# A four-layer attention and expert network on one core: second-pass products two tiles ahead in TensorE's order everywhere, the causal mask on TensorE, the experts' steps spread over slots

## The chip, the cores and the metric

One core of a Trainium2 chip runs the whole program in one launch. The metric is the time of one execution on the device in microseconds (us), smaller is better. The engines named below are TensorE (PE, with PEld for its weight loads), VectorE (DVE), ScalarE (ACT), GpSimd (POOL) and SyncE (SP, which here only issues DMAs). The two versions compute the same function.

## The reference

The input x has 4 sequences of 1024 tokens and 128 features. Four attention sublayers and four expert sublayers follow each other, each with a residual:

```python
x = x + attn_a0(layernorm(x));  x = x + moe0(layernorm(x))   # causal softmax attention
x = x + attn_b0(layernorm(x));  x = x + moe0(layernorm(x))   # full attention, scores * decay mask
x = x + attn_a1(layernorm(x));  x = x + moe1(layernorm(x))   # 68 offsets back, scores + bias, gated
x = x + attn_b1(layernorm(x));  x = x + moe1(layernorm(x))   # causal, rotary positions
# each attention, 16 heads of 8:  softmax(q @ k.T * 8**-0.5 [* mask | + bias]) @ v
# moe0: 8 experts, top 2:  gelu(x @ w_in[e] + b) @ w_out[e] + b2, weighted by the router
# moe1: silu(x @ w1[e]) @ w2[e], weighted, plus a shared gated expert silu(g) * u @ down
```

The layers are called causal, decay, sparse and rope below, after their attention.

## The kernel before

**Steps and units.** Attention works in 64 steps, 16 per layer: one step is one sequence b and a group g of four heads. A step holds units; a unit is one block of 128 keys against 512 queries, for four heads, so four tiles. A step has 12 units (48 tiles) in the causal, sparse and rope layers, where a unit on the diagonal holds fewer queries (512, 384, 256 or 128 columns), and 16 units (64 tiles of 512) in the decay layer. For each tile k of step n the engines do, in their own written order, one slot of a common schedule.

**Two passes.** The softmax needs each row's maximum first. The first pass (`first_scores`, line 705 with the mask in line 708) computes the scores of the next step, n+1, in banks of a ring of three; DVE takes the maxima (`maxima`, line 1411 plain, line 1420 together with the table of decays or biases). At the end the maxima are negated, turned on PE (`turn_maxima`), copied (`copy_row`) and stored by DMA as one more row of the query operand QA (`store_row`). The second pass (`second_scores`, line 746, or line 742 for the far tiles of the decay layer) writes scores minus maximum into one of three score banks, so tile k may be written only when the exponential of tile k-3 has been taken. Then, on near tiles, DVE multiplies or adds the table (line 1672); in the decay layer PE adds the maximum row afterwards (`lower_scores`, line 760); in the sparse layer the fourth head of a unit gets its bias from three matmuls instead (line 752 of the profile). ACT takes the exponential into Ex (line 1387), which has room for two units. In the causal and rope layers POOL clears what lies above the diagonal in Ex once per diagonal unit (line 1820). `values` (line 729, fp32) multiplies a whole unit with V and accumulates.

**Order on PE.** In slot k of the causal, sparse and rope layers PE issues `second_scores` of tile k itself; in the decay layer that of tile k+2 (`early = LAG`). Behind it come the first-pass products due in this slot, some more as `ahead` finds room in the ring, `lower_scores` of tile k, in the last slot of a unit (x == 3) `values` of the unit before, and then side slots. The values of a step's last unit come behind its last slot. The matmuls of the two passes use 63 or 64 rows of the array; `HEADS` and `FIRST_HEADS` are ordered so that neighbours use opposite halves.

**Side slots.** All other work (projections, layer norms, routing, experts) is cut into slots that `advance` spreads over the tiles, in the same order on each engine. An expert takes four slots on every engine. For each: PE `w_up` product (line 860), ACT copies it to xh and makes the argument in poly (lines 1347, 1348, or 1353, 1354), in the first two layers DVE's polynomial (1621) and ACT's tanh (1340), then POOL adds one (1766), multiplies by xh (1769) and by the token weights (1779), and PE multiplies by `w_down` (line 878). POOL does its three operations in one slot, or in two.

## Time and profile before

| | |
|---|---|
| median of 2 runs | 6493.16 us (6493.03 to 6493.3) |
| the profiled execution | 6508.31 us, of which the profile's span is 6506.6 us |
| mean granted TensorE clock | 0.697 |
| first exponential of the causal, decay, sparse, rope layer | about 279, 1473, 3523, 5350 us |

The profile's page gives for each engine the busy time, and the granted TensorE clock in tenths of full speed (full is 2.4 GHz, the other level 1.2 GHz). Rows of waits say who ended an engine's idle time. PE's busy time counts each matmul to its modelled end, and overlapping ones once. Idle time of PEld means little, since loads run ahead of matmuls; idle time of PE itself is what counts below.

### The profile page before, as it was taken

The numbers are of one execution on the slowest core, as the hardware profiler recorded it, in microseconds if no ns is written. First come the engines' busy times: TensorE is split into PE (matmuls) and PEld (weight loads), VectorE is DVE, ScalarE is ACT, GpSimd is POOL, SyncE is SP. The second block draws the span as 40 slices with busy tenths as digits, with TensorE's granted clock in tenths as the row PEclk, the third lists the DMA queues.
The fourth block names the chain that finished last, engine by engine and source line by source line (L and its number), as shares of the span: only waits on it lengthen the run. The fifth ranks groups of instructions, "written<-read, shape, count | busy, mean of one in ns | idle before, by whom it ended". The sixth has DMA issues, their size and how long they took to land. (4 is left out here: it accounts for less than half of the span.)

```text
span 6506.6 us, 62271 instructions
## 1 busy us (share of the span) xinstructions
PE 4741.1 (73%) x19709; PEld 1463.2 (22%) x19709; DVE 3045.4 (47%) x7956; ACT 2254.6 (35%) x4554; POOL 1563.4 (24%) x1317
## 2 busy tenths in 40 slices
PE   0597877877777767767767766667667677888995
PEld 0122222321211112111212212212212122323332
DVE  2454544455565555555544444443443444445440
ACT  0243444433433324333333323223222223444452
POOL 0113433331220002101201201203113123533445
PEclk9766666666865667767766666667666667778887
DMA  6211212131122121111211111112121112121111
GB/s 180 72 42 46 65 38 68 49 86 53 45 69 57 30 54 47 55 48 51 55 43 36 35 42 37 43 47 58 42 54 30 44 41 56 48 59 51 49 38 45
DMA packets 205171, 342.87 MB, mean 53 GB/s; under 512 B 37238, under 2 KB 108422, under 8 KB 204828
## 3 DMA queue, kind: packets, MB, share of 16 engines
q1 hardware_dynamic: 195040, 306.91, 17.4%
q10 hardware_dynamic: 9804, 31.98, 1.7%
q8 instruction: 159, 2.61, 0.2%
q14 instruction: 168, 1.38, 0.1%
HBM read 284.44 MB, written 85.65 MB: 57 GB/s over the span
## 5 line engine op out<-in xcount | busy, mean ns | idle before, releaser
L1387 ACT ACTIVATE Ex<-bank 128x512 f32<-128x512 f32 (+3 forms) x3328 | 1647.1, 525 | 3178.8 <-PE bank L760 980.6
L705 PE MATMUL bank<-KA,QA 63*128 63x512 bf16 (+3 forms) x3328 | 1293.0, 450 | 889.7 <-DVE mx L1420 582.8
L1420 DVE CUSTOM_DVE_ANT_0 waste<-bank,tab_m 128x512 bf16<-128x512 f32 (+3 forms) x1792 | 1070.2, 627 | 611.4 <-PE bank L705 610.1
L746 PE MATMUL bank<-QA,KA 64*128 64x512 bf16 (+4 forms) x2816 | 1063.0, 426 | 171.4 <-ACT Ex L1387 149.3
L1672 DVE TENSOR_TENSOR bank<-bank,tab_e 128x512 f32<-128x512 f32 (+1 forms) x1088 | 666.6, 625 | 1038.8 <-PE bank L746 929.4
L1411 DVE TENSOR_REDUCE mx<-bank 128x1 f32<-128x512 f32 (+3 forms) x1536 | 801.1, 553 | 657.1 <-PE bank L708 500.3
L729 PE MATMUL bank<-Ex,V_sb 128*9 128x512 f32 (+3 forms) x6656 | 1031.9, 704 | 21.9 <-POOL Ex L1820 11.2
L1766 POOL TENSOR_SCALAR common<-common 128x512 f32<-128x512 f32 x272 | 404.8, 1488 | 1886.6 <-ACT common L1340 1341.0
L705 PEld LDWEIGHTS bank<-KA,QA 63*128 63x128 bf16 x3328 | 289.3, 98 | 1650.8 <-DVE mx L1420 973.6
L746 PEld LDWEIGHTS bank<-QA,KA 64*128 64x128 bf16 (+1 forms) x2816 | 235.9, 98 | 1124.1 <-issue 554.2
L878 PE MATMUL bank<-w_down,common 128*128 128x128 f32 x2176 | 414.4, 349 | 50.3 <-POOL common L1779 50.0
L860 PE MATMUL bank<-xT,w_up 128*128 128x512 f32 x576 | 413.6, 808 | 32.9 <-DVE mx L1420 31.4
L742 PE MATMUL bank<-QF,KF 97*128 97x512 bf16 x512 | 269.0, 526 | 210.7 <-ACT Ex L1387 210.4
L1820 POOL TENSOR_SCALAR_AFFINE_SELECT Ex<-Ex 128x512 f32<-128x512 f32 x256 | 165.4, 646 | 968.0 <-ACT Ex L1387 967.9
L878 PEld LDWEIGHTS bank<-w_down,common 128*128 128x128 f32 x2176 | 356.5, 248 | 175.4 <-issue 92.2
L1779 POOL TENSOR_TENSOR common<-common 128x512 f32<-128x512 f32 x272 | 357.7, 1315 | 25.0 <-DMA common<-wt_d 6.6
L1769 POOL TENSOR_TENSOR common<-common 128x512 f32<-128x512 f32 x272 | 349.1, 1284 | 22.8
L760 PE MATMUL bank<-QA,pick 64*128 64x512 bf16 x512 | 263.6, 515 | 76.4 <-DVE bank L1672 76.4
L708 PE MATMUL bank<-tri,ident_b 128*128 128x128 bf16 x1024 | 260.9, 255 | 0.0
L793 PE MATMUL bank<-xT,w 128*128 128x512 f32 x160 | 139.5, 970 | 122.7 <-issue 115.4
L1621 DVE SCALAR_TENSOR_TENSOR common<-common 128x512 f32<-128x512 f32 x128 | 118.7, 928 | 205.9 <-ACT common L1348 205.0
L752 PE MATMUL bank<-tab_m,ident_b 128*128 128x512 bf16 (+3 forms) x576 | 194.1, 466 | 0.0
(145 smaller groups left out, 2721.1 us busy)
## 6 DMA issues: line engine op xcount, KB each, us to landing
common<-wt_d SPq DMA_DIRECT2D x272, 256.0 KB, 3.3
q_d<-split SPq DMA_DIRECT2D x192, 96.0 KB, 1.9
k_d<-split SPq DMA_DIRECT2D x192, 96.0 KB, 1.9
tab_e<-decay_t SPq DMA_DIRECT2D x32, 512.0 KB, 5.3
tab_m<-decayb_t SPq DMA_DIRECT2D x32, 480.0 KB, 5.7
QA<-q_d SPq DMA_DIRECT2D x128, 96.0 KB
KA<-k_d SPq DMA_DIRECT2D x128, 96.0 KB
KF<-k_d SPq DMA_DIRECT2D x192, 64.0 KB, 3.2
```

Source lines behind the costliest of these rows:

```text
L705: ins = nc.tensor.matmul(dst[:, 0:width], QA[n % 3][rows, hd % 2, i * P:(i + 1) * P], KA[n % 3][rows, hd % 2, m * CH:m * CH + width], star ...
L729: ins = nc.tensor.matmul(bank[O_BANK][32 * hd:32 * hd + VW, q0:CH], V_sb[:, b, g, j, hd * VW:(hd + 1) * VW], Ex[:, (U0[n] + u) % 2, hd, 0: ...
L746: ins = nc.tensor.matmul(dst, KA[n % 3][rows, hd % 2, j * P:(j + 1) * P], QA[n % 3][rows, hd % 2, I * CH + q0:(I + 1) * CH], start=True, s ...
L860: nc.tensor.matmul(dst, w_up[:, e, :], xT[:, c * CH:(c + 1) * CH], start=True, stop=True).then_inc(up_made.sem, 1)
L878: ins = nc.tensor.matmul(bank[Y_BANK][:, k * P:(k + 1) * P], h[item % 2][:, k * P:(k + 1) * P], w_down[:, e, :], start=bool(first and shar ...
L1387: nc.scalar.activation(Ex[:, (U0[n] + u) % 2, hd, 0:CH - q0], score_bank(n, u, x)[:, 0:CH - q0], ACT.Exp).then_inc(exped.sem, 1)
L1411: nc.vector.tensor_reduce(mx[:, hd, i, m:m + 1], src, AX.X, ALU.max).then_inc(m_taken.sem, 1)
L1420: nc.vector.tensor_tensor_reduce(out=waste[:, s % 2, 0:width], in0=src, in1=tab_m[:, e % 2, c0:c0 + width], scale=1.0, scalar=NEG * 1e8, o ...
L1672: nc.vector.tensor_tensor(s, s, tab_e[:, hd, c0:c0 + CH - q0], ALU.mult if p.full else ALU.add).then_inc(biased.sem, 1)
L1766: nc.gpsimd.tensor_scalar(poly[q % 2], poly[q % 2], 1.0, None, ALU.add).then_inc(ex_raised.sem, 1)
L1769: nc.gpsimd.tensor_tensor(h[item % 2], poly[q % 2], xh[q % 2], ALU.mult).then_inc(ex_gated.sem, 1)
L1779: nc.gpsimd.tensor_tensor(h[item % 2], h[item % 2], Wb[item % 3], ALU.mult).then_inc(ex_weighted.sem, 1)
```

## The change

`second_scores` now runs two tiles ahead in all layers. `values` of the unit before stand in the slot x == 2, and those of a step's last unit in the third slot of the next step, with ACT's copy and SP's store moved behind them. `ahead` stands at the end of the slot, behind `lower_scores` and `values`, and only uses a bank whose maximum belongs to an earlier slot (`>=` for `>`). The first pass of the next step ends one unit sooner (`UM`). The causal mask of the second pass is a 128x128 matmul of PE behind each diagonal tile; POOL's clearing and the waits for it are gone. In the experts, each engine has one operation per slot: ACT copies in slot 0 and makes the argument from xh (no longer from the bank) in slot 1, DVE follows in slot 2, ACT's tanh in slot 3, POOL's three operations in three slots behind (from slot 4, or 2 in the last two layers), `w_down` in slot 10 in all layers. The windows of the side jobs start 0.2 of a step later.

```diff
-        self.UM = self.U - (1 if self.full else 2)
+        self.UM = self.U - (2 if self.full else 3)
...
-                return 6 if ffns[l]["shared"] else 10
+                return 10
...
-                        if u in p.diagonal:
-                            pe.wait_ge(*masked(D0[n] + p.diagonal.index(u) + 1))
...
+                        if u in p.diagonal:
+                            ins = nc.tensor.matmul(dst[:, 0:P], tri[:], ident_b[:], start=False, stop=True, skip_group_check=True)
...
-                            if ring_time[-len(RING)] > now[0]:
+                            if ring_time[-len(RING)] >= now[0]:
...
-                    LAG = 2
+                    LAG, VALUES_AT = 2, 2
...
-                        early = LAG if p.full else 0
-                        for k in range(early):
+                        for k in range(LAG):
                             second_scores(n, *units[k])
...
-                            if k + early < len(units):
-                                second_scores(n, *units[k + early])
+                            if k + LAG < len(units):
+                                second_scores(n, *units[k + LAG])
...
                             if more:
                                 first_scores(n + 1, range(issued, taken_by(n, k)))
-                                issued = ahead(n, k, max(issued, taken_by(n, k)))
+                                issued = max(issued, taken_by(n, k))
                             if p.full and not p.far[u]:
                                 lower_scores(n, u, x)
-                            if x == GH - 1:
+                            if x == VALUES_AT:
                                 if u > 0:
                                     values(n, u - 1)
-                                if more and u == p.UM:
+                                elif n > 0:
+                                    values(n - 1, PLAN[n - 1].U - 1)
+                            if more:
+                                issued = ahead(n, k, issued)
+                                if x == GH - 1 and u == p.UM:
                                     turn_maxima(n + 1)
                             now[0] += 1
                             for i in range(advance[K0[n] + k]):
                                 next(slots)
-                        values(n, p.U - 1)
+                    values(N - 1, PLAN[N - 1].U - 1)
...
-                            sp.wait_ge(*summed(U0[n - 2]))
+                            sp.wait_ge(*scores(S0[n - 2]))
+                            sp.wait_ge(*lowered(L0[n - 2]))
...
+                            if u == 1 and x == 0 and n > 0:
+                                store_output(n - 1, 1)
...
-                            if s % 4 == 0 and 1 <= q <= 2 * NU and not shared:
-
-                                act.wait_ge(*ex_poly(up - polys_skipped(l)))
-                                nc.scalar.activation(poly[(q - 1) % 2], poly[(q - 1) % 2], ACT.Tanh, scale=GELU_C).then_inc(ex_tanh.sem, 1)
-                            if s % 4 == 0 and q < 2 * NU:
+                            if q < 2 * NU and s % 4 == 0:
                                 src = bank[ring_bank["up", l, b, q]]
                                 act.wait_ge(*up_made(up + 1))
                                 act.wait_ge(*ex_gated(max(0, up - 1)))
                                 if not shared:
                                     act.wait_ge(*half_made(l + 1))
-                                    nc.scalar.activation(xh[q % 2], src, ACT.Identity, bias=b_half[:, q % NU:q % NU + 1], scale=0.5)
-                                    nc.scalar.activation(poly[q % 2], src, ACT.Square, bias=b_half[:, q % NU:q % NU + 1],
+                                    nc.scalar.activation(xh[q % 2], src, ACT.Identity, bias=b_half[:, q % NU:q % NU + 1],
                                                          scale=0.5).then_inc(up_taken.sem, 1)
                                 elif q % NU == NU - 1:
                                     nc.scalar.activation(xh[q % 2], src, ACT.Copy).then_inc(up_taken.sem, 1)
                                 else:
-                                    nc.scalar.activation(xh[q % 2], src, ACT.Copy, scale=0.5)
-                                    nc.scalar.activation(poly[q % 2], src, ACT.Tanh, scale=0.5).then_inc(up_taken.sem, 1)
+                                    nc.scalar.activation(xh[q % 2], src, ACT.Copy, scale=0.5).then_inc(up_taken.sem, 1)
+                            if q < 2 * NU and s % 4 == 1 and not (shared and q % NU == NU - 1):
+                                act.wait_ge(*up_taken(up + 1))
+                                nc.scalar.activation(poly[q % 2], xh[q % 2], ACT.Tanh if shared else ACT.Square).then_inc(ex_arg.sem, 1)
+                            if q < 2 * NU and s % 4 == 3 and not shared:
+                                act.wait_ge(*ex_poly(up + 1 - polys_skipped(l)))
+                                nc.scalar.activation(poly[q % 2], poly[q % 2], ACT.Tanh, scale=GELU_C).then_inc(ex_tanh.sem, 1)
...
+                                    if u == 0 and n > 0:
+                                        copy_output(n - 1, 1)
...
-                            if s % 4 == 1 and q < 2 * ups(l) and not ffns[l]["shared"]:
-                                v.wait_ge(*up_taken(Q0[l] + 2 * ups(l) * b + q + 1))
+                            if s % 4 == 2 and q < 2 * ups(l) and not ffns[l]["shared"]:
+                                v.wait_ge(*ex_arg(Q0[l] + 2 * ups(l) * b + q + 1))
...
+                        def raise_tanh(q):
+                            e, up, item = place_of(q)
+                            if shared and e == NU - 1:
+                                return
+                            if shared:
+                                pool.wait_ge(*ex_arg(args_before(l) + 2 * (NU - 1) * b + q - q // NU + 1))
+                            else:
+                                pool.wait_ge(*ex_tanh(up + 1 - polys_skipped(l)))
+                            nc.gpsimd.tensor_scalar(poly[q % 2], poly[q % 2], 1.0, None, ALU.add).then_inc(ex_raised.sem, 1)
+                            raised[0] += 1
...
+                        late = 2 if shared else 4
                         for s in range(len(phase_costs("experts", l))):
-                            q = s // 4
-                            if shared:
-                                if s % 4 == 1 and q < 2 * NU:
-                                    gate(q)
-                                if s % 4 == 3 and q < 2 * NU:
-                                    weigh(q)
-                            else:
-                                if s % 4 == 1 and 1 <= q <= 2 * NU:
-                                    gate(q - 1)
-                                    weigh(q - 1)
+                            for step, then in enumerate((raise_tanh, gate, weigh)):
+                                q, r = divmod(s - late - step, 4)
+                                if r == 0 and 0 <= q < 2 * NU:
+                                    then(q)
...
-                        p = PLAN[n]
-                        for u in range(p.U):
-                            for x in range(GH):
-                                if x == GH - 1 and u in p.diagonal:
-                                    pool.wait_ge(*exped(S0[n] + (u + 1) * GH))
-                                    tile = Ex[:, (U0[n] + u) % 2, :, 0:P]
-                                    nc.gpsimd.affine_select(out=tile, in_=tile, compare_op=ALU.is_ge, fill=0.0, base=0,
-                                                            pattern=[[0, GH], [1, P]], channel_multiplier=-1).then_inc(masked.sem, 1)
-                                for i in range(advance[K0[n] + u * GH + x]):
-                                    next(slots)
+                        for k in range(PLAN[n].U * GH):
+                            for i in range(advance[K0[n] + k]):
+                                next(slots)
```

On PE in step 34 (sparse layer), between the values of two units, before. KA,QA is the first pass, QA,KA the second.

```order
L746 MATMUL bank<-QA,KA 128x512
L705 MATMUL bank<-KA,QA 128x256 x2
L746 MATMUL bank<-QA,KA 128x512
L705 MATMUL bank<-KA,QA 128x512 x2
L746 MATMUL bank<-QA,KA 128x512
L705 MATMUL bank<-KA,QA 128x512 x2
L746 MATMUL bank<-QA,KA 128x512
L752 MATMUL bank<-tab_m,ident_b 128x512 x3
L729 MATMUL bank<-Ex,V_sb 9x512 x4
```

The same place in the changed kernel.

```order
L746 MATMUL bank<-QA,KA 128x512
L707 MATMUL bank<-KA,QA 128x256 x2
L746 MATMUL bank<-QA,KA 128x512
L707 MATMUL bank<-KA,QA 128x512 x3
L746 MATMUL bank<-QA,KA 128x512
L754 MATMUL bank<-tab_m,ident_b 128x512 x3
L707 MATMUL bank<-KA,QA 128x512
L746 MATMUL bank<-QA,KA 128x384
L729 MATMUL bank<-Ex,V_sb 9x512 x4
```

The products of the second pass stand two tiles earlier: the first ones of the next, 384 wide unit are already in the row ahead of the values.

On PE in step 21 (decay layer), four near tiles, before. QA,pick is `lower_scores`, QF,KF a far tile of the second pass.

```order
L746 MATMUL bank<-QA,KA 128x512
L760 MATMUL bank<-QA,pick 128x512
L746 MATMUL bank<-QA,KA 128x512
L705 MATMUL bank<-KA,QA 128x512
L760 MATMUL bank<-QA,pick 128x512
L742 MATMUL bank<-QF,KF 128x512
L760 MATMUL bank<-QA,pick 128x512
L742 MATMUL bank<-QF,KF 128x512
L705 MATMUL bank<-KA,QA 128x512
L760 MATMUL bank<-QA,pick 128x512
L729 MATMUL bank<-Ex,V_sb 9x512 x4
```

The same four tiles in the changed kernel.

```order
L746 MATMUL bank<-QA,KA 128x512
L762 MATMUL bank<-QA,pick 128x512
L707 MATMUL bank<-KA,QA 128x512 x2
L746 MATMUL bank<-QA,KA 128x512
L762 MATMUL bank<-QA,pick 128x512
L742 MATMUL bank<-QF,KF 128x512
L762 MATMUL bank<-QA,pick 128x512
L729 MATMUL bank<-Ex,V_sb 9x512 x4
L707 MATMUL bank<-KA,QA 128x512
L742 MATMUL bank<-QF,KF 128x512
L762 MATMUL bank<-QA,pick 128x512
```

First-pass products that stood between a tile's second product and its lowering now stand behind the lowering, and the values come one tile sooner.

On PE in step 54 (rope layer), diagonal tiles 384 wide, before (tri,ident_b is the mask of the first pass).

```order
L746 MATMUL bank<-QA,KA 128x384
L705 MATMUL bank<-KA,QA 128x384
L708 MATMUL bank<-tri,ident_b 128x128
L705 MATMUL bank<-KA,QA 128x384
L708 MATMUL bank<-tri,ident_b 128x128
L746 MATMUL bank<-QA,KA 128x384
L705 MATMUL bank<-KA,QA 128x384
L708 MATMUL bank<-tri,ident_b 128x128
```

The same tiles in the changed kernel.

```order
L746 MATMUL bank<-QA,KA 128x384
L749 MATMUL bank<-ident_b,tri 128x128
L707 MATMUL bank<-KA,QA 128x384
L710 MATMUL bank<-tri,ident_b 128x128
L746 MATMUL bank<-QA,KA 128x384
L749 MATMUL bank<-ident_b,tri 128x128
L707 MATMUL bank<-KA,QA 128x384
L710 MATMUL bank<-tri,ident_b 128x128
```

Each diagonal tile of the second pass now has a mask matmul of its own; there are 1024 such tiles in the program.

## Rows read from the trace of the kernel before

**Rows 1.** Windows: stretch, its length, then busy of each engine, granted clock, DMA.

```profile
279.00:1472.00 1193.00, 968.37 (x4426) 324.02 (x4426) 581.99 (x1308) 502.51 (x1082) 392.39 (x361) 0.69 0.21 56
1473.00:3523.00 2050.00, 1524.29 (x5468) 358.35 (x5468) 1100.98 (x2946) 718.85 (x1289) 273.48 (x202) 0.67 0.18 50
3523.00:5350.00 1827.00, 1237.42 (x4810) 392.70 (x4810) 806.66 (x2471) 517.67 (x1067) 344.90 (x262) 0.64 0.15 42
5350.00:6507.00 1157.00, 951.01 (x4839) 365.78 (x4838) 467.34 (x1063) 492.37 (x1080) 534.74 (x474) 0.79 0.18 49
```

**Rows 2.** Waits of PE in the sparse layer: us in total, times, longest.

```profile
PE bank L705 <- DVE mx L1420: 450.5, 329, 12.6
```

**Rows 3.** Waits of DVE in the sparse layer.

```profile
DVE bank L1672 <- PE bank L746: 805.1, 402, 7.0
```

**Rows 4.** Timeline of step 34: start, us, engine, line; [idle before <-releaser].

```profile
3787.40 0.95 PE L705 MATMUL bank<-KA,QA 63*128 63x512 bf16 x2 [1.12 <-DVE mx L1420]
...
3788.14 0.63 PE L746 MATMUL bank<-QA,KA 64*128 64x512 bf16 x1
3788.81 0.70 DVE L1672 TENSOR_TENSOR bank<-bank,tab_e 128x512 f32<-128x512 f32 x1 [1.13 <-PE bank L746]
...
3790.51 0.61 PE L746 MATMUL bank<-QA,KA 64*128 64x512 bf16 x1
```

**Rows 5.** Waits of PE in the decay layer.

```profile
PE bank L742 <- ACT Ex L1387: 208.0, 282, 1.7
PE bank L705 <- DVE mx L1420: 116.0, 115, 22.3
PE bank L746 <- ACT Ex L1387: 97.0, 123, 1.5
```

**Rows 6.** Timeline of step 21, near tiles.

```profile
2145.62 0.63 PE L705 MATMUL bank<-KA,QA 63*128 63x512 bf16 x1
...
2146.04 0.63 PE L760 MATMUL bank<-QA,pick 64*128 64x512 bf16 x1
...
2146.77 0.60 ACT L1387 ACTIVATE Ex<-bank 128x512 f32<-128x512 f32 x1 [5.33 <-PE bank L760]
...
2147.42 0.60 PE L746 MATMUL bank<-QA,KA 63*128 63x512 bf16 x1 [0.75 <-ACT Ex L1387]
...
2148.49 0.60 ACT L1387 ACTIVATE Ex<-bank 128x512 f32<-128x512 f32 x1 [1.12 <-PE bank L760]
```

**Rows 7.** Timeline, start of step 21.

```profile
2089.24 0.39 PE L746 MATMUL bank<-QA,KA 63*128 63x512 bf16 x1 [2.44 <-DMA QA<-nrow]
```

**Rows 8.** Waits of PE in the causal layer.

```profile
PE bank L705 <- DVE mx L1411: 110.8, 72, 12.4
```

**Rows 9.** Timeline of PE, causal layer, first-pass masks at the lower clock.

```profile
610.89 0.29 PE L708 MATMUL bank<-tri,ident_b 128*128 128x128 bf16 x1
611.11 0.29 PE L705 MATMUL bank<-KA,QA 63*128 63x128 bf16 x1
```

**Rows 10.** Timeline of PE, rope layer, at the full clock.

```profile
5877.78 0.23 PE L708 MATMUL bank<-tri,ident_b 128*128 128x128 bf16 x1
5877.94 0.52 PE L705 MATMUL bank<-KA,QA 63*128 63x512 bf16 x2
5878.17 0.38 PE L746 MATMUL bank<-QA,KA 64*128 64x512 bf16 x1
5878.40 0.39 PE L705 MATMUL bank<-KA,QA 63*128 63x512 bf16 x1
5878.40 0.39 PE L746 MATMUL bank<-QA,KA 64*128 64x512 bf16 x1
```

**Rows 11.** The page: POOL's clearing, count, busy and mean, idle before it.

```profile
L1820 POOL TENSOR_SCALAR_AFFINE_SELECT Ex<-Ex 128x512 f32<-128x512 f32 x256 | 165.4, 646 | 968.0 <-ACT Ex L1387 967.9
```

**Rows 12.** Windows: rope steps 54 and 55; decay step 20.

```profile
5815.30:5924.50 109.20, 101.39 (x605) 40.83 (x607) 51.16 (x100) 61.10 (x133) 75.65 (x66) 0.95 0.20 54
...
1986.00:2101.00 115.00, 91.05 (x291) 14.11 (x290) 62.41 (x166) 37.51 (x67) 0.00 (x0) 0.59 0.08 21
```

46 lines of the change are left out of this document (20 added, 26 removed).

## Prediction

> **What bounds the kernel now.** I read the windows by layer first [rows 1]. In each of the four PE is the busiest engine, so it is the engine to watch, but it is not full. Its busy share is 968/1193 = 81% in the causal layer, 74% in the decay layer, 68% in the sparse layer and 82% in the rope layer (the last row also holds the tail with the last experts). The four rows leave PE idle for 225, 526, 590 and 206 us, together 1547 us. A gain in time comes out of these, or out of PE's clock, which stood at 0.69, 0.67, 0.64 and 0.79.
>
> Then I ask, layer by layer, whom PE waits for.
>
> In the sparse layer it is DVE: 450.5 us before first-pass products, which need a ring bank whose maximum is not yet taken [rows 2]. But DVE itself waits 805 us for the second-pass product of the tile whose bias it is to add [rows 3]. Each waits for the other. The timeline shows the circle [rows 4]: PE waits 1.12 us for a maximum, issues first-pass products, then at 3788.14 the next second-pass product; only at 3788.81 can DVE add the bias, having idled 1.13 us; the next second-pass product comes at 3790.51, 2.37 us after the last. DVE has 0.6 us of bias and 0.7 us of maximum to do per wide tile.
>
> In the decay layer, where the second pass is two tiles ahead already, PE waits 208 + 97 us for ACT, in 405 waits of about 0.75 us, and 116 us for DVE [rows 5]. There the circle is another [rows 6]: the lowering of tile k is issued at 2146.04, behind a first-pass product of 2145.62; ACT's exponential starts at 2146.77 and lasts 0.60 us; the product that reuses a bank waits 0.75 us for it, until 2147.42.
>
> In the causal layer PE waits for DVE for 111 us [rows 8] and for the rest in small pieces; the rope layer has the same code and the same busy share. With four fifths busy, they are the nearest to PE-bound.
>
> **The change, term by term, at the granted clock of before.** All terms are against the profiled span of 6506.6 us.
>
> 1. *Two tiles ahead in the sparse layer.* When DVE comes to the bias of tile k, its product has been there for two slots. DVE goes from maximum to bias without a stop, the ring is freed about 1.1 us sooner in each wide slot, and PE's 450.5 us [rows 2] shrink, with some 60 us of like waits behind other forms of the maximum and before expert products. What remains are slots in which several narrow first-pass products share three ring banks. I take three quarters of the 510, **-385 us**. Ends: -205 (if only the bias stops wait, and the exponential takes their place, see rival B) and -510 (all).
>
> 2. *Decay layer, order in the slot.* The lead is unchanged, but the first-pass products that `ahead` issues stood ahead of the lowering, and now stand behind it, where PE would otherwise wait for the exponential. One such product is 0.4 us of PE (2145.62 to 2146.04, [rows 6]). If 60% of the 405 waits get one, that is 243 x 0.42 = 102 us. The strict condition on the ring takes perhaps 43 of the 116 us for DVE [rows 5]. **-145 us**, ends -50 and -250.
>
> 3. *Step ends.* Values of the last unit no longer stand between two steps, and the row of maxima is stored a unit sooner. At the start of step 21 PE idled 2.44 us for that row's DMA [rows 7], with a tail of exponentials before. I take 3 us for 16 decay steps and 1 us for about 32 others: **-80 us**, ends -30 and -150.
>
> 4. *The mask on PE.* 1024 matmuls of 128 columns over the whole array, in PE's order. The like instruction of the first pass takes 0.22 us to the next one's start at the lower clock (610.89 to 611.11, [rows 9]) and 0.16 us at the full clock (5877.78 to 5877.94, [rows 10]); the mean of 0.19 gives 195 us. It also separates products on opposite halves of the array that started together, as the two at 5878.40 [rows 10]; the pair before them, at 5878.17, did not. Counted over the two layers, 466 of 1538 second-pass products, 30%, have a partner that starts within 0.02 us. A broken pair costs the columns of one product, 0.23 us for 512 at the full clock and 0.42 at the lower [rows 10, 6], so about 0.2 us for the mean of 320: 1024 x 0.3 x 0.2 = 61 us. **+256 us.** Ends: 1024 x 0.16 x 0.8 = +133, if a fifth falls where PE is idle, and 1024 x 0.22 + 1024 x 0.21 = +440, if every tile loses a partner.
>
> 5. *POOL's clearing* goes, 165 us of POOL [rows 11]. On POOL the experts' operations stood behind it, and it stood waiting for ACT for 968 us; PE hardly waited for it, so that alone is worth about 10 us. Expert copies free their ring bank one ACT operation sooner (some 30 us of small PE waits), `w_down` waits less for POOL (some 15 us), and the strict ring condition and freer banks take 25 of the 111 us for DVE in the causal layer [rows 8] and 20 in the rope layer. **-100 us**, ends 0 and -200. The steps of an expert now take ten slots before `w_down` instead of six in the last two layers; at the very end, where nothing else runs, POOL's three operations in a row still set the pace, so I cost that at 0 (cover: POOL; without it a slot or two, 5 us). The wider spacing of the windows is costed at 0 too.
>
> New waits: `values` of a step's first unit (slot 6) need the bank of the last output, which ACT copies in slot 3; behind PE's wait stand its first-pass and lowering products, but three slots, 3 us or more, lie between. SP stores that output behind the loads of step n+2, which by then wait for nothing but products already issued; ACT's next copy is two units or more away. I cost both at 0; were ACT late there, it would be 0.6 us in each of 63 steps.
>
> Sum: -385 - 145 - 80 + 256 - 100 = -454 us, so 6053 us. By layer: sparse about 1400, decay 1850, causal and rope together some 50 us longer or equal.
>
> **The clock.** The same products take 0.60 us at the lower and 0.39 us at the full level [rows 6, 10], a factor of about 1.6. Stretches in which PE is busier have more of the full level: rope steps 54 and 55, 93% busy, had 0.95, decay step 20, 79% busy, 0.59 [rows 12]. With 1237 us of work in about 1440, the sparse layer would be at 86%. I take +0.10 of granted clock there (to 0.74), +0.06 in the decay layer and +0.03 in the others. A granted clock g means a share f = 2g - 1 at full level, and a rate of f + (1 - f)/1.6. Sparse: 0.73 to 0.805, 9% of 1237 = -115 us. Decay: 0.75 to 0.80, 6% of 1524 = 86, of which half counts, as ACT and DVE are in its circle: -43. Causal and rope: 2.7% of 2175 = -59. Together **-215 us**.
>
> That makes 6506.6 - 454 - 215 = 5838; the execution is 1.7 us longer than its span, and the median lies 15 us below it, so **5825 us**, 10% less than before.
>
> **Rivals.**
>
> *No help from the clock* (25%). It has stayed near 0.6 at 79% busy before [rows 12]. Then 6040 us, 5950 to 6200 with the bounds of the terms.
>
> *B: the exponential takes DVE's place* (12%). `second_scores` of tile k+2 may only be issued when tile k-1's exponential is done, and that comes after its bias. In the decay layer just this wait costs 305 us [rows 5]. If the sparse layer's wide slots go from 2.4 to the decay layer's 1.7 to 1.9 us (2146.77 to 2148.49, [rows 6]), some 20 such slots in each of 16 steps give 0.6 x 20 x 16 = 190 us. With -100 for the decay layer, -60 and -100 for terms 3 and 5 and +256 for the mask the sum is -194: 6300 us, and 6480 if the mask is at its upper end. Against it: in the sparse layer nothing of PE stands between bias and exponential.
>
> *C: the full clock nearly throughout* (7%). Rope steps 54 and 55 had 0.95 when packed [rows 12]. At that clock the four layers' PE work is 772 + 1191 + 938 + 832 = 3733 us by the rates above, with 204 us of masks, some 930 us of idle time left and 279 us before the first exponential: 5150 us. The Trainium skill (TensorE: Matmul & The Clock Gate, section "Why this matters for your kernels") says to keep long idle gaps out between bursts of matmuls, and the clock then stays at its upper level; by that rule, applied to layers without long gaps, C would be the likeliest. The trace of the decay step does not agree: gaps of 0.75 us and a granted clock of 0.59.
>
> *D, slower: the mask on a full engine* (4%). The causal and rope layers are PE-bound, each lost pair is paid in full, and term 4 is +440; the lead yields less than that if DVE's stops in the sparse layer move to the ring instead of going. It turns slower when terms 1, 2, 3, 5 and the clock together stay under 256 to 440 us. With -250: about 6680 us.
>
> **Chances.** Forecast 50% (its own range 5650 to 5950), no clock 25%, B 12%, C 7%, D 4%, the rest unnamed. The range from 5480 to 6230 leaves out B, D, and most of C. Two per cent, 130 us, is about what a measurement of this kernel can tell from no change. Faster by more than that (below 6363): all but D and the upper part of B, 0.88. Within it 0.09, slower 0.03.
>
> **What would show it.** In the sparse layer, DVE's wait for the second product, 805 us, near zero, and PE's wait for the maxima below 150 us; its steps from 114 to about 80 us. In the decay layer, PE's waits for ACT at about 200 us instead of 305, steps of some 113 us. In the causal layer, PE busy above 90%, the step no shorter than before by more than 2 us, and masks in second pass at 0.16 to 0.22 us from start to start. The granted clock at 0.75 or more over the span. Wrong would be the forecast if the sparse layer kept over 1600 us, if exponentials became the thing that PE waits for there, or if the causal layer grew by over 100 us.

## The result, and the profile after

The changed kernel takes 6175.93 us (6172.78 to 6179.08, 2 runs) against 6493.16 us: 0.9504 [0.947 to 0.9537], 4.9% less time. The forecast was 5825 us. Executions of one kernel differ by up to 1.4% (the kernel before took 6460 to 6549 us in the comparisons below). The profiled execution has a span of 6177.3 us, 329 us less than before. The page of the changed kernel, its span, PE's busy time, the granted clock in 40 slices, and two of DVE's lines (busy, mean ns, idle before):

```profile
span 6177.3 us, 63775 instructions
PE 4972.6 (80%) x20685; PEld 1592.7 (26%) x20733; DVE 3017.8 (49%) x7956; ACT 2185.4 (35%) x4554; POOL 1386.6 (22%) x1061
...
PEclk9655657556576555667667678787888778687687
...
L1430 DVE CUSTOM_DVE_ANT_0 waste<-bank,tab_m 128x512 bf16<-128x512 f32 (+3 forms) x1792 | 1083.5, 629 | 983.8 <-PE bank L707 980.5
...
L1682 DVE TENSOR_TENSOR bank<-bank,tab_e 128x512 f32<-128x512 f32 (+1 forms) x1088 | 662.3, 623 | 176.2 <-PE bank L746 122.5
```

The windows by layer, to be read against [rows 1] (length, busy of PE, PEld, DVE, ACT, POOL, granted clock, DMA share, GB/s; the last one also holds the tail). Like those of before, they start some 11 us behind the layers' first exponentials, which stand at 269.7, 1607.8, 3636.5 and 4860.0 us; in the kernel before they stand at 267.8, 1461.6, 3512.3 and 5339.3 us, and not at the 279, 1473, 3523 and 5350 of its table. The lengths of the layers are not touched by this.

```profile
281.00:1619.00 1338.00, 1220.35 (x4918) 415.89 (x4917) 573.19 (x1300) 487.99 (x1072) 296.21 (x229) 0.61 0.18 48
1619.00:3647.00 2028.00, 1552.67 (x5470) 362.24 (x5472) 1089.55 (x2953) 701.19 (x1295) 265.37 (x203) 0.66 0.19 52
3647.00:4871.00 1224.00, 969.49 (x4726) 331.22 (x4769) 792.99 (x2470) 487.10 (x1065) 337.61 (x256) 0.81 0.22 62
4871.00:6178.00 1307.00, 1167.09 (x5403) 459.65 (x5402) 474.45 (x1068) 486.32 (x1088) 470.66 (x357) 0.76 0.16 44
```

The change acts differently in each of the four layers. Measured from first exponential to first exponential (in the rope layer to the last one, so without the tail), and with the clock of just that stretch:

| layer | before, us / clock | after | difference | forecast, with its clock |
|---|---|---|---|---|
| causal | 1194 / .69 | 1338 / .61 | +144 | some +115 with rope |
| decay | 2051 / .67 | 2029 / .66 | -22 | some -240 |
| sparse | 1827 / .64 | 1223 / .81 | -604 | some -540 |
| rope | 1031 / .80 | 1187 / .77 | +156 | with causal |

In the **sparse layer** the circle between PE and DVE is gone, and PE's wait for exponentials, 13.9 us before, has become its longest. PE's waits there, and DVE's, to be read against [rows 2] (450.5) and [rows 3] (805.1):

```profile
PE bank L746 <- ACT Ex L1395: 150.8, 178, 5.4
...
PE bank L707 <- DVE mx L1430: 19.3, 38, 4.8
```

```profile
DVE bank L1682 <- PE bank L746: 97.2, 94, 3.7
```

The timeline of a wide stretch (start, duration, engine, line) answers to [rows 4]. The product of 4100.42 is that of the tile behind the one whose bias is added at 4102.01; DVE comes to that bias straight from its last maximum, with no idle time in the row. What PE waits for is now an exponential:

```profile
4100.42 0.39 PE L746 MATMUL bank<-QA,KA 64*128 64x512 bf16 x1 [1.08 <-ACT Ex L1395]
...
4101.40 0.69 DVE L1430 CUSTOM_DVE_ANT_0 waste<-bank,tab_m 128x512 bf16<-128x512 f32 x1
...
4102.01 0.70 DVE L1682 TENSOR_TENSOR bank<-bank,tab_e 128x512 f32<-128x512 f32 x1
```

In the **decay layer** PE waits for ACT hardly less than in [rows 5] (180.4 + 89.0 = 269.4 us, before 305), and the wait that leads the list is one that the prediction had not listed: the lowering waits for DVE's bias. Before (first line), it did so in 18 waits, now in 121.

```profile
PE bank L760 <- DVE bank L1672: 70.6, 18, 21.1
...
PE bank L762 <- DVE bank L1682: 190.3, 121, 6.1
PE bank L742 <- ACT Ex L1395: 180.4, 246, 16.0
PE bank L746 <- ACT Ex L1395: 89.0, 122, 10.4
```

One such stretch, against [rows 6]. The `values` of slot x == 2 (L729) stand ahead of the lowering of slot 3, so that lowering comes at 2338.06, 2.9 us after the last; ACT has then been idle for 2.30 us, and DVE 2.56 us for a first-pass product that also stands behind:

```profile
2335.16 0.60 PE L762 MATMUL bank<-QA,pick 64*128 64x512 bf16 x1
...
2335.70 1.89 PE L729 MATMUL bank<-Ex,V_sb 128*9 128x512 f32 x8
...
2338.06 0.60 PE L762 MATMUL bank<-QA,pick 64*128 64x512 bf16 x1
...
2338.70 0.60 ACT L1395 ACTIVATE Ex<-bank 128x512 f32<-128x512 f32 x1 [2.30 <-PE bank L762]
2338.85 0.69 DVE L1430 CUSTOM_DVE_ANT_0 waste<-bank,tab_m 128x512 bf16<-128x512 f32 x1 [2.56 <-PE bank L707]
```

In the **causal layer** PE's waits for maxima went from 110.8 us [rows 8] to 12.4, those for exponentials from 31.9 to 73.4, but PE's busy time grew from 968 to 1220 us, more than that. It is 91% busy at a lower clock than when it was 81% busy; some 85 us of the busy time are the lower clock's own (an estimate, worked out at the end).

```profile
PE bank L746 <- ACT Ex L1395: 73.4, 83, 3.8
PE bank L707 <- DVE mx L1421: 12.4, 7, 5.5
```

PE's timeline in rope step 54, at the full clock, against [rows 10]. Between two second-pass products there is now a mask, and nothing starts together:

```profile
5429.59 0.39 PE L746 MATMUL bank<-QA,KA 64*128 64x512 bf16 x1
5429.91 0.23 PE L749 MATMUL bank<-ident_b,tri 128*128 128x128 bf16 x1
5430.07 0.39 PE L746 MATMUL bank<-QA,KA 64*128 64x512 bf16 x1
5430.39 0.23 PE L749 MATMUL bank<-ident_b,tri 128*128 128x128 bf16 x1
5430.55 0.23 PE L707 MATMUL bank<-KA,QA 63*128 63x128 bf16 x1
5430.71 0.23 PE L710 MATMUL bank<-tri,ident_b 128*128 128x128 bf16 x1
5430.87 0.28 PE L707 MATMUL bank<-KA,QA 63*128 63x256 bf16 x1
```

From one start to the next on PE, idle time left out, the 1024 masks take 198 us in all (0.16 us at the full, 0.22 at the lower clock). Of the 1534 second-pass products of the two layers that the trace records, 189 share their start with a neighbour on either side (under 0.02 us apart); before it was 719 of 1537.

### The profile page after: what moved, and what is told of

The parts are those of the page before. It is cut to its first block and busy times, and to the rows that moved or that the text cites. A ratio compares the mean times of both kernels' runs of the same rounds, so it can differ in the third digit from the quotient of the medians.

```text
span 6177.3 us, 63775 instructions
## 1 busy us (share of the span) xinstructions
PE 4972.6 (80%) x20685; PEld 1592.7 (26%) x20733; DVE 3017.8 (49%) x7956; ACT 2185.4 (35%) x4554; POOL 1386.6 (22%) x1061
## 5 line engine op out<-in xcount | busy, mean ns | idle before, releaser
L1395 ACT ACTIVATE Ex<-bank 128x512 f32<-128x512 f32 (+3 forms) x3328 | 1617.6, 525 | 2269.3 <-PE bank L762 1087.3
L746 PE MATMUL bank<-QA,KA 64*128 64x512 bf16 (+4 forms) x2816 | 1069.8, 420 | 368.8 <-ACT Ex L1395 361.8
L707 PE MATMUL bank<-KA,QA 63*128 63x512 bf16 (+3 forms) x3328 | 1192.8, 438 | 81.1 <-DVE mx L1430 26.1
L729 PE MATMUL bank<-Ex,V_sb 128*9 128x512 f32 (+3 forms) x6656 | 1092.9, 741 | 0.1
L746 PEld LDWEIGHTS bank<-QA,KA 64*128 64x128 bf16 (+1 forms) x2816 | 254.8, 98 | 1161.8 <-ACT Ex L1395 713.1
L707 PEld LDWEIGHTS bank<-KA,QA 63*128 63x128 bf16 x3328 | 266.4, 98 | 1020.3 <-issue 473.6
L762 PE MATMUL bank<-QA,pick 64*128 64x512 bf16 x512 | 265.2, 518 | 195.1 <-DVE bank L1682 194.5
L880 PE MATMUL bank<-w_down,common 128*128 128x128 f32 x2176 | 393.3, 336 | 32.7 <-POOL common L1794 32.7
L742 PE MATMUL bank<-QF,KF 97*128 97x512 bf16 x512 | 268.8, 531 | 181.8 <-ACT Ex L1395 180.4
L1786 POOL TENSOR_TENSOR common<-common 128x512 f32<-128x512 f32 x272 | 344.2, 1266 | 155.8 <-PE bank L880 139.6
L880 PEld LDWEIGHTS bank<-w_down,common 128*128 128x128 f32 x2176 | 338.2, 237 | 134.0 <-issue 82.1
L1794 POOL TENSOR_TENSOR common<-common 128x512 f32<-128x512 f32 x272 | 344.3, 1266 | 21.5 <-DMA common<-wt_d 0.2
L749 PE MATMUL bank<-ident_b,tri 128*128 128x128 bf16 x1024 | 266.6, 260 | 0.0
L1356 ACT ACTIVATE common<-bank 128x512 f32<-128x512 f32 x144 | 86.0, 597 | 395.7 <-PE bank L862 369.9
```

What stands on the lines that cost most here:

```text
L707: ins = nc.tensor.matmul(dst[:, 0:width], QA[n % 3][rows, hd % 2, i * P:(i + 1) * P], KA[n % 3][rows, hd % 2, m * CH:m * CH + width], star ...
L729: ins = nc.tensor.matmul(bank[O_BANK][32 * hd:32 * hd + VW, q0:CH], V_sb[:, b, g, j, hd * VW:(hd + 1) * VW], Ex[:, (U0[n] + u) % 2, hd, 0: ...
L746: ins = nc.tensor.matmul(dst, KA[n % 3][rows, hd % 2, j * P:(j + 1) * P], QA[n % 3][rows, hd % 2, I * CH + q0:(I + 1) * CH], start=True, s ...
L880: ins = nc.tensor.matmul(bank[Y_BANK][:, k * P:(k + 1) * P], h[item % 2][:, k * P:(k + 1) * P], w_down[:, e, :], start=bool(first and shar ...
L1395: nc.scalar.activation(Ex[:, (U0[n] + u) % 2, hd, 0:CH - q0], score_bank(n, u, x)[:, 0:CH - q0], ACT.Exp).then_inc(exped.sem, 1)
L1786: nc.gpsimd.tensor_tensor(h[item % 2], poly[q % 2], xh[q % 2], ALU.mult).then_inc(ex_gated.sem, 1)
```

## The experiments

Each was compared with the kernel before on its own chip, in three rounds; the ratio is to that kernel. Layer times are read as in the table above, from one profiled execution of each kernel. They are good to some 60 us in the causal layer: values_last below changes nothing there, and yet its causal layer took 1279 us at a clock of .67, against 1338 at .61. The rope layer is the same in both (1187 us, .77).

### The mask

**undo_mask**: the changed kernel with POOL's clearing again.

```diff
-                        if u in p.diagonal:
-                            ins = nc.tensor.matmul(dst[:, 0:P], tri[:], ident_b[:], start=False, ...)
+                        if u in p.diagonal:      # in values
+                            pe.wait_ge(*masked(D0[n] + p.diagonal.index(u) + 1))
...                                              # and POOL's affine_select back in its queue
```

> The changed kernel with the causal mask of the second pass on POOL again (no mask matmul behind the 1024 diagonal tiles). Theory M (the mask): in the causal and rope layers the mask matmuls take 198 us of PE by their own start-to-start times, the second-pass products went from 331 to 497 us because their partners on the other half of the array were lost, and the granted clock fell from 0.69 to 0.61 in the causal layer because PE is busy with short full-array instructions. Without the mask the causal layer falls from 1338 us to 1150 or less, the rope layer from 1187 to about 1000, the whole to 5800 to 5880 us, and the clock of the causal layer returns to 0.68 or more. Rival L (the lead and the later ahead broke the pairs and cost the clock, the mask costs only its own 198 us and some of it falls where PE idled): causal 1260, rope 1110, the whole about 6020 us, fewer than 200 pairs in the causal layer and its clock still near 0.62.

5763.46 us, 0.8878 [0.8821 to 0.8935]. Theory M held, with some 40 us more than it said. The mask on PE costs 412 us, more than the whole change gained. Causal and rope layer in the windows:

```profile
284.00:1384.00 1100.00, 918.55 (x4403) 310.75 (x4399) 576.45 (x1295) 479.05 (x1071) 383.45 (x355) 0.74 0.22 58
...
4629.00:5750.00 1121.00, 943.89 (x4878) 371.93 (x4870) 465.93 (x1064) 481.12 (x1085) 546.09 (x482) 0.83 0.18 51
```

By layer it is 238 us in the causal and 186 us in the rope layer. PE has 302 us less of busy time in the first; the masks' own slots there are 105 us. Second-pass products that share a start are 559.

**before_mask**: the kernel before, with its mask on PE and nothing else changed.

> The kernel before with one part of the change: the causal mask of the second pass as a PE matmul behind each of the 1024 diagonal tiles, and no clearing by POOL. Theory M: the price is that of the change, own time 0.16 to 0.22 us each (198 us), partners lost (about 80 us in each of the two layers), and a lower clock; the causal layer goes from 1194 to about 1400 us, the rope layer from 1031 to about 1200, the whole to 6850 to 6900 us; pairs in the causal layer fall from 284 to below 150. Rival I (in the kernel before, PE idles for 222 and 136 us in these layers and part of the mask falls there): 6650 to 6750 us.

6816.71 us, 1.048 [1.0414 to 1.0546]: some 310 us slower (causal +160, rope +110), at a clock of .63 instead of .69 and .78 instead of .80. Alone, this part makes the kernel slower, if by less than theory M had it (6850 to 6900 us).

**mask_behind**: the same 1024 masks, each held back until behind the next first-pass product, where one follows in the slot (611 tiles).

```diff
                         if u in p.diagonal:
-                            ins = nc.tensor.matmul(dst[:, 0:P], tri[:], ident_b[:], start=False, ...)
+                            pending.append(dst)
+                            return
...
                             nc.tensor.matmul(..., start=True, stop=True)      # in first_scores
+                            mask_scores()
```

> The changed kernel, with the mask matmul held back behind the next first-pass product where one follows in the slot (611 of the 1024 diagonal tiles), so that the two products on opposite halves of the array stand side by side again. The number of matmuls is the same. Theory P (lost partners are a good part of the mask's 424 us): second-pass products take about 100 us less in both layers together, and with the clock that follows the whole falls to 5980 to 6080 us. Rival S (the mask costs by its own slots and the weight loads of the whole array, which stay): within 40 us of 6176.

5860.36 us, 0.9009 [0.8943 to 0.9074]: 316 of the 412 us are back with not one instruction fewer, more than the 96 to 196 us that theory P expected. Its timeline at the same place as above (L754 second product, L704 mask, L714 first product, L718 its mask):

```profile
5206.81 0.39 PE L754 MATMUL bank<-QA,KA 64*128 64x512 bf16 x1
5207.04 0.22 PE L714 MATMUL bank<-KA,QA 63*128 63x128 bf16 x1
5207.19 0.23 PE L704 MATMUL bank<-ident_b,tri 128*128 128x128 bf16 x1
5207.26 0.22 PE L718 MATMUL bank<-tri,ident_b 128*128 128x128 bf16 x1
5207.41 0.28 PE L714 MATMUL bank<-KA,QA 63*128 63x256 bf16 x1
```

The same four instructions take 5430.87 - 5430.07 = 0.80 us in the changed kernel and 5207.41 - 5206.81 = 0.60 us here: the next product starts 0.23 us after the second-pass product instead of 0.32 for a mask, and the second of two masks follows the first after 0.07 us instead of 0.16. Nothing shares a start in these rows: what is saved here are changes between half-height products (63 or 64 rows of the array) and full-height masks (all 128), of which there are two fewer. Over both layers 375 second-pass products share their start, against 189, which at the prediction's 0.2 us is some 40 us. The granted clock is back too, 0.71 and 0.86 in its windows, and by the estimate at the end the clock is the larger part, some 200 us:

```profile
286.00:1466.00 1180.00, 1034.66 (x4914) 356.47 (x4906) 568.68 (x1298) 486.27 (x1071) 296.11 (x229) 0.71 0.21 54
...
4699.00:5847.00 1148.00, 991.24 (x5389) 399.78 (x5388) 467.24 (x1066) 485.85 (x1088) 470.18 (x357) 0.86 0.19 51
```

**mask_twice**: the changed kernel with each mask issued twice.

```diff
+                            nc.tensor.matmul(dst[:, 0:P], tri[:], ident_b[:], start=False, stop=False, ...)
                             ins = nc.tensor.matmul(dst[:, 0:P], tri[:], ident_b[:], start=False, stop=True, ...)
```

> The changed kernel with each second-pass mask matmul issued twice in a row (the exponentials of masked places stay 0). It adds 1024 matmuls of the same form in 512 of each of the causal and rope layers' places and parts no pair of products that is not parted already. Theory slots (the price of the mask is the time of its own instruction): the mask's slots in the changed kernel are 198 us in all, so about +200 us, 6375 us. Theory pairs (most of the price is the parted pairs and what follows from them): only the short slot is added, as in the run with the mask held behind, where it was 0.127 to 0.163 us: at most +150 us, and more likely half of that, 6230 to 6320 us, with the second products' slots (268 and 229 us) unchanged. Theory clock (full-height matmuls by themselves lower the granted clock in these layers): more than +300 us and a granted clock below 0.60 in the causal layer.

6150.04 us (6129.37 to 6207.22), 0.945 [0.9396 to 0.9504]: 1024 more matmuls cost nothing that can be measured, less than any of the three theories said. At the lower clock:

```profile
5402.56 0.29 PE L746 MATMUL bank<-QA,KA 64*128 64x128 bf16 x1 [0.31 <-ACT Ex L1396]
5402.78 0.29 PE L749 MATMUL bank<-ident_b,tri 128*128 128x128 bf16 x1
5402.86 0.31 PE L750 MATMUL bank<-ident_b,tri 128*128 128x128 bf16 x1
5403.10 1.47 PE L729 MATMUL bank<-Ex,V_sb 128*9 128x384 f32 x8
```

A mask in front of another takes 0.07 to 0.08 us; the one with a product of the other form behind it 0.15 (rope layer) to 0.25 (causal layer). The added slots are 75 us in the trace, and the granted clock of the two layers (.63 and .81 against .61 and .77) was higher, which hides some 60 us of them by the estimate at the end. So a mask beside another costs about 0.07 us, a fraction of the 0.4 us (412/1024) that a mask costs where it stands; the rest lies in what is on either side of it, and in the clock.

The Trainium skill (TensorE: Matmul & The Clock Gate, section "Why this matters for your kernels") says that small products in different row groups run at the same time, starting a few ns apart. The trace agrees for the products that share a start (719 of 1537 before). With a matmul over all rows between two of them, they do not share it.

### The lead

**before_lead**: the kernel before with the lead in the sparse layer too, and nothing else.

```diff
-                        early = LAG if p.full else 0
+                        early = LAG if p.full or p.adds else 0
```

> The kernel before with one part of the change: second_scores two tiles ahead in the sparse layer too (the decay layer has it already), all else as before. Theory L: the lead alone takes DVE's 805 us of waits away there; the sparse layer falls from 1827 to about 1300 us, its clock rises from 0.64 to about 0.78, the whole to about 5970 us. Rival E (ahead's strict condition, the deferred values and the spread experts are needed as well): the sparse layer stays above 1450 us, the whole above 6120.

5988.38 us, 0.9214 [0.915 to 0.9279]: this one line is 7.9%, some 510 us, more than the whole change. All of it is in the sparse layer (1827 to 1314 us, clock .64 to .78), where DVE's wait for the second product is 123.5 us instead of 805.1. What remains there, PE's wait for maxima, 162.3 us, is down to 19.3 in the changed kernel. The waits for the exponential are already there:

```profile
PE bank L705 <- DVE mx L1420: 162.3, 116, 16.2
PE bank L746 <- ACT Ex L1387: 83.4, 113, 1.7
```

**lead_all**: the same in all layers (`early = LAG`).

> The kernel before with second_scores two tiles ahead in all layers, nothing else changed. Against the lead in the sparse layer alone (5988 us): where PE is nearly full it has little to gain from a lead; causal 1130 to 1180 us, rope 990 to 1030, the whole 5920 to 5990 us. Rival (ACT's wait for the second product, 471 us in the causal layer before, is on the path there as well): causal below 1080, the whole below 5880.

6112.0 us, 0.9385 [0.9324 to 0.9446], 124 us more than before_lead. In the causal (+62) and rope layer (+76), where DVE adds no bias to the second product, two tiles of lead gain nothing; 535 second-pass products share their start instead of 716, at a clock of .67 and .80 instead of .71 and .82. Both the expectation (5920 to 5990 us) and its rival (below 5880) missed this. Whether the lead costs in these two layers of the changed kernel too, no run tells; best_b below has it, and there 748 products share their start.

### The decay layer

**undo_ahead**: the changed kernel with `ahead` at its old place and its old condition. **ahead_loose** changes only the condition, **ahead_place** only the place.

```diff
-                                issued = max(issued, taken_by(n, k))
+                                issued = ahead(n, k, max(issued, taken_by(n, k)))   # place
...
-                            if ring_time[-len(RING)] >= now[0]:
+                            if ring_time[-len(RING)] > now[0]:                      # condition
```

> The changed kernel with ahead in its old place (behind the first-pass products due, ahead of lowering and values) and with its old condition on the ring, in all layers. Theory A: PE's wait at the lowering for DVE's bias (190 us) falls below 90 us as DVE gets its first-pass products earlier, the decay layer falls to about 1950 us; the sparse layer gains or loses less than 40. Theory V: the lowering stands behind first-pass products again, decay 2040 to 2100 us. In the sparse layer the loose condition brings back some of PE's waits for DVE (from 19 us to 80 or more), sparse 1260 to 1300 us.

> The changed kernel with only the ring condition of ahead as before (> for >=): PE may again issue a first-pass product into a bank whose maximum belongs to the same slot. The place of ahead stays at the slot's end. Theory C (the strict condition starves DVE of first-pass products, and so delays its biases): most of what the old ahead gained comes back, 5900 to 5980 us, PE's wait at the lowering falls from 190 to below 60 us. Theory Pl (the place counts): 6120 us or more.

> The changed kernel with only the place of ahead as before (ahead of lowering and values), the strict condition kept. Theory C: 6080 to 6200 us. Theory Pl: 5920 to 6000 us, the decay layer at about 1900.

| run | us | ratio to before | decay layer, us | PE waits there: L762 for DVE | for ACT |
|---|---|---|---|---|---|
| changed | 6175.93 | 0.9504 | 2029 | 190.3 | 269.4 |
| undo_ahead | 5913.87 | 0.9092 [0.9016, 0.9168] | 1867 | 25.3 | 308.2 |
| ahead_loose | 5817.0 | 0.8935 [0.8885, 0.8985] | 1848 | 85.9 | 272.4 |
| ahead_place | 6019.87 | 0.9241 [0.9193, 0.929] | 1909 | 65.4 | 321.0 |

The decay layer of undo_ahead fell further than the expected 1950 us, and its sparse layer is 1179 us, where 1260 to 1300 was expected. ahead_loose came out below the 5900 us of theory C, ahead_place between its two theories. The rows for ahead_loose:

```profile
PE bank L742 <- ACT Ex L1395: 175.3, 251, 14.3
PE bank L746 <- ACT Ex L1395: 97.1, 106, 9.7
PE bank L762 <- DVE bank L1682: 85.9, 63, 5.5
```

The strict condition is what costs: 359 us in the whole. In the decay layer it is 181 us. There it holds first-pass products back a slot, DVE waits for them (767.1 us, in ahead_loose 533.0, before 546.7), its biases come later, and the lowering waits for those. The profiled execution of ahead_loose is also shorter by 109 us in the causal, 41 in the sparse and 43 in the rope layer, and its clock is higher, .69 in the causal and .80 in the rope layer, with every mask where it was. The new place does save waits for ACT, but 36 to 52 us of them. With the strict condition it costs 156 us in the whole, with the old one it gives 97, of which the profiled executions show little in the decay layer (19 us).

**values_last**: in the decay layer `values` at x == 3 again.

```diff
-                            if x == VALUES_AT:
+                            if x == (GH - 1 if p.full else VALUES_AT):
```

> The changed kernel, with the values of the unit before in the last slot (x == 3) again in the decay layer only. Theory V: in the decay layer the values, 1.9 us of PE at the lower clock, now stand ahead of the lowering of the fourth near tile, and ACT idles 2.3 us there (2338.70) where it idled 1.3; with them behind it the decay layer falls from 2029 to about 1930 us, the whole to about 6080. Rival A (the gain of the decay layer was eaten by ahead, which leaves DVE without first-pass products, so that its bias comes late and PE waits 190 us for it at the lowering): the decay layer stays within 30 us of 2029.

6019.18 us, 0.9276 [0.9216 to 0.9337]. The decay layer is 112 us shorter, and the lowering's wait for DVE is 102.2 us. Another 59 us are the causal layer, which the edit does not touch. As an edit alone, x == 2 looks like a loss there. It isn't one with the old `ahead`, see best_a and best_b.

### The experts, and the parts put together

**undo_experts**: the experts' operations two per slot as before, on ACT, DVE and POOL.

> The changed kernel with the experts' operations as before (ACT's argument from the bank in the same slot, tanh in the next expert's first slot, POOL's three operations in one or two slots, w_down in slot 6 in the last two layers). Theory M: the spread experts hardly matter, since PE does not wait for POOL in either kernel; 6150 to 6230 us. Rival X (spreading them helped much, by freeing ring banks earlier): 6300 us or more, most of the loss in the sparse and rope layers, and PE waits of over 100 us for DVE's maxima and ACT's copies come back.

6338.52 us, 0.9739 [0.9673 to 0.9805]: the spread is worth 162 us by the medians. The profiled execution shows 108 of them: sparse 55, rope 30, decay 22, none in the causal layer. The rival's time came, but not its waits: those for maxima are 54.6 us, with the spread 47.5. What grew is PE's wait for exponentials at L746, from 361.8 to 436.6 us. That ACT's expert operations, two in a slot, hold the exponentials up would fit this; no run separates it.

**best_a** puts together POOL's mask, the old `ahead` and values_last; **best_b** the first two alone; **best_c** is best_b with `ahead` at its new place.

> The three corrections that gained alone, together: mask on POOL again (-413 us), ahead in its old place and with its old condition (-262), values in the last slot in the decay layer (-157). Theory A+V+M: the first and the rest act in different layers, the two in the decay layer partly on the same waits; 5480 to 5580 us. Rival: the two in the decay layer are the same gain, and in the causal layer mask and ahead as well: 5600 to 5680 us.

> Mask on POOL and the old ahead, values in slot x == 2 in all layers. With values in the last slot the decay layer had 1977 us, with the old ahead alone 1867: the two corrections work on the same slots and against each other. Theory: decay 1850 to 1880 us, causal, sparse and rope as in the combination of all three, the whole 5480 to 5530 us. Rival (the decay layer differs because its clock does, not its order): above 5580.

> The changed kernel with the mask on POOL again and the ring condition of before in ahead, which keeps its new place behind the lowering. Against the version with the old place as well (5500 us) it tells what the place is worth once the mask is off PE. Theory additive: with the mask on PE the place gave 97 us (5914 to 5817), so 5400 us, decay layer below 1860 us. Rival, it is taken up by the mask's side: 55 to 59 us of these 97 lay in the causal layer, where PE was held up by the masks; with them gone it is worth 20 us or less there, so 5460 to 5500 us, with the decay layer at 1850 to 1875 us either way.

best_a 5614.59 us (its rival's figure, not the sum of the single gains), 0.8634 [0.8571 to 0.8696]; **best_b 5500.25 us, 0.844 [0.8397 to 0.8483]**; best_c 5522.38 us, 0.8479 [0.8437 to 0.8521]. best_b beats both kernels, the changed one by 11%. Its decay layer is 1875 us, that of best_a 1977: with the old `ahead`, x == 2 is worth 102 us. The place of `ahead`, worth 97 us with the mask on PE, makes no difference that these runs can tell without it; best_c's expectation of 5400 us is refuted. Windows of best_b:

```profile
291.00:1353.00 1062.00, 885.40 (x4402) 302.12 (x4399) 570.92 (x1293) 476.08 (x1071) 383.89 (x355) 0.75 0.23 60
1353.00:3228.00 1875.00, 1471.30 (x5469) 356.62 (x5470) 1086.81 (x2959) 703.28 (x1294) 268.96 (x205) 0.70 0.20 56
3228.00:4397.00 1169.00, 935.64 (x4751) 325.66 (x4794) 792.73 (x2470) 489.74 (x1068) 337.89 (x258) 0.82 0.23 66
4397.00:5502.00 1105.00, 927.93 (x4874) 367.43 (x4866) 464.57 (x1063) 477.53 (x1085) 547.34 (x482) 0.84 0.20 52
```

## Why the prediction was wrong

The sign and the range held; the size was twice too large: -669 us was forecast and -329 came, both against the profiled span. To set the sum against the result, the clock has to be taken out with the rate that the prediction used, f + (1 - f)/1.6 with f = 2g - 1, on PE's busy time after. This is an estimate.

| | clock part | the rest | forecast: clock, rest |
|---|---|---|---|
| sparse | -166 | -438 | -115, -427 |
| decay | +16 | -38 | -43, -201 |
| causal and rope | +85 + 31 = +116 | +184 | -59, +174 |
| sum | -34 | -292 | -217, -454 |

(The stretch before the first exponential and the tail make the last 3 us. The +174 is what the prediction's sum leaves for the causal and rope layers; its line by layer gave them "some 50 us longer or equal", which doesn't add up to its own sum.) Two steps failed. Of what was to show them, the granted clock of .75 (it is .713), 200 us of waits for ACT in the decay layer (269) and its steps of 113 us (127) did not come. Two of its three signs of error did: the causal layer grew by more than 100 us, and exponentials became what PE waits for most in the sparse layer. That the range held owes something to terms 3 and 5, which were worth more than booked.

**The clock** was the larger one, 180 us. The prediction let it rise in every layer because PE would be busier. It rose in the sparse layer, by more than forecast (.64 to .81), but fell in the two layers in which PE became busiest, and two parts of the change bring it back, each without the other. One is the mask's place: undo_mask has .74 and .85, and mask_behind, with the same number of masks, 611 of them behind a first-pass product instead of in front of one, .71 and .88. The other is the strict ring condition: ahead_loose has .69 and .80, and .759 over the whole span, with the masks where they were. In the causal layer some .05 of such a difference can be chance (values_last has .67 there). Why the chip grants less stays open. "Busier" was the wrong quantity: PE's share in the causal layer is 91% at .61, 84% at .74 in undo_mask. In the rope layer the clock stood at the lower level for 57 us on end (5718 to 5775) while PE was never idle:

```profile
5718.00:5775.00 57.00, 57.00 (x198) 18.91 (x196) 19.57 (x35) 17.11 (x38) 17.56 (x13) 0.50 0.09 27
```

**Term 2, the decay layer's order**, was the other, some 160 us. Its forecast mechanism, that a first-pass product fills the wait for the exponential, took 36 us off 305 instead of about 102. (The 305 and 116 us of [rows 5] were not all of PE's waits there either: 70.6 us at the lowering were left out.) And the strict condition, which the prediction booked as a gain of 43 us because PE's 116 us for DVE would shrink, was the loss: those 116 us went down to 3, while the lowering's 70.6 us went up to 190.3, by way of a DVE that got its products late. Taking PE's wait away at one place by letting it issue later moves the wait to the next consumer. With the old condition the layer is 1848 us, where 1850 was predicted, but that is partly luck: the 1850 were at the clock of before, .67, and these are at .72, which by the estimate is some 65 us of them. The whole kernel then takes 5817 us, close to the forecast of 5825, for the same reason in part: the mask costs more than booked, and terms 3 and 5 give more.

**Term 1, the sparse lead**, had the right mechanism and size: DVE's wait 805 to 97 us, PE's for maxima to 19.3, steps of 1223/16 = 76 us. What rival B feared came, 150.8 us for exponentials, but a third of what went. Within a step it is, from one wide exponential to the next, 1.6 us in the mean and 1.2 in the median, where it was 2.4 and 2.3 before; B had 1.7 to 1.9.

**Term 3, the step ends**, was worth more than the 80 us: from the start of a step's last exponential to that of the next step's first it is 9.1 us before and 5.9 after in the decay layer (means of 15), 6.1 and 3.1 in the sparse, 4.1 and 2.0 in the causal, 3.3 and 2.6 in the rope layer, together 134 us, a part of which is the other terms' work. PE's wait for `nrow` [rows 7] is gone.

**Term 4, the mask**, +256 at the clock of before, was right as far as it went: of the 425 us by layer that undo_mask gives back, the same estimate puts 138 + 74 = 212 us on the clock and 213 on slots and pairs. Its parts are near too: the masks' slots are 198 us (195), and 370 products lost a shared start against undo_mask, at 0.2 us 74 us (61). (Its 466 of 1538 counted only products that share a start with the one behind; with either neighbour it was 719 of 1537.) What it missed is that these 198 us are a price of the place and not of the instruction, about 0.07 us a mask next to its like, and the clock. The upper end, +440, was the total price, clock included.

**Term 5** counted the experts' spread near zero beyond some 45 us of small waits; it was worth 108 to 162, by a wait that it did not name, PE's for exponentials.

**Rivals.** "No help from the clock" (6040 us, 5950 to 6200) was the closest: over the whole span the clock went from .697 to .713, and the 136 us that its figure lacks are about what the decay layer missed. C was refuted: the rope layer, in which PE's longest idle time is 2.6 us, stood at .77, and the causal layer, with five idle times of 3.2 to 5.5 us, at .61. The Trainium skill's rule from the section named in the prediction, to keep long idle gaps out and so hold the upper level, doesn't hold in this trace as a sufficient condition: 57 us without any idle time at the lower level, as shown above. D was a real mechanism with its price at the upper end; the sparse lead paid for it.

## What to carry to other kernels

Before adding a small matmul to a full PE, look at what stands on either side of it. Between half-height products a full-height one costs the change of form on both sides, parts products that would have started together, and here went with a lower clock; moving 611 of 1024 gave back 316 us of 412. Next to an instruction of its own form it costs about 0.07 us. Look for an order before you count instructions. And when a condition lets an engine issue later to spare it a wait, follow its product to the consumer, and the consumer's product back: DVE was only half busy, but it was in the circle. Parts of a change should be priced one by one and in pairs, since `values` at x == 2 was a loss of 112 us with one `ahead` and a gain of 102 with the other.

## What was unexpected of the hardware

A full-height matmul of 128 columns takes 0.07 us at the full and 0.08 us at the lower clock when another of its form follows, but 0.16 and 0.22 us when a half-height product follows; the half-height product in front of it takes 0.32 us for 512 columns to the mask's start, and 0.23 us to that of a product. The granted clock of two layers moved by 0.10 with the order of the same instructions (mask_behind against the changed kernel: .61 to .71, and .77 to .88), and it stayed at its lower level for 57 us in which PE was never idle.
